# A macaron transformer block on eight cores: ring staging of 4608 columns, one opening transfer, value projection first, and the residual's root in heads 2 to 4

## The chip, the cores and the metric

The kernel runs on all 8 cores of one Trainium2 chip (trn2). Each core is an independent program on its own 128 rows of the output; no core sends anything to another. The metric is the device time in microseconds of the slowest core, lower is better. Each core has the engines TensorE (PE), VectorE (DVE), ScalarE (ACT) and GpSimd (POOL), and SyncE (SP), which here only issues transfers. They run side by side and wait for one another by semaphores that the kernel sets by hand.

## The reference, cut to what matters

```python
def ffn(x):                              # B, S, D = 4, 256, 256; 16 heads of 128; 16 experts, top 6, 176 wide
    h = rmsnorm(x, ln1_w)
    q, k, v = h @ wq, h @ wk, h @ wv     # (D, 2048) each
    attn = softmax(causal(q @ k.T / sqrt(128)))
    x = x + (attn @ v) @ wo
    t = rmsnorm(x, ln2_w)
    cw = renormalised top 6 of softmax(t @ gate_w.T)
    routed = sum over e of cw[:, e] * (silu(t @ eg_w[e].T) * (t @ eu_w[e].T)) @ ed_w[e].T
    shared = silu(t @ sg_w.T) * (t @ su_w.T) @ sd_w.T
    return x + routed + shared

x = x + 0.5 * ffn(layernorm(x))
x = x + linear_attention(layernorm(x))   # 16 heads of 16, cumulative sums over the tokens
x = x + 0.5 * ffn(layernorm(x))          # the same weights again
```

All data are float32.

## The kernel before, in words

A core owns one tile of 128 tokens of one of the four sequences. Because attention looks back, it also computes the first tile of that sequence: tile 0 is the past, tile 1 (`OWN`) its own. For an even core both are the same tile, with a mask that hides the past. The stages are a start (layer norm, RMS norm, transposes), the first attention (`attention(0)`, both tiles), the first MoE, the linear attention ("gla"), the second attention and the second MoE (own tile only).

Matrix products are made in two halves of each float32 value: a rounded high part and the low remainder. A product is three matmuls: high by low, high by high, low by high. So every weight has to be split after it has landed. `ORDER` lists the 104 weight pieces in the order of use; a piece is 128 partitions by 512 columns (attention) or up to 768 columns (MoE). SP loads piece n into one of `RAW = 4` places of `SLOT = 768` columns of the tile `raw` (L392 to L404), and waits ahead of piece n for `weight_ready` of piece n - 4. Then either ACT (`round_weights`, L470, at L477) or POOL (L418, for the pieces in `POOL_ROUNDS`) rounds the high part, and POOL subtracts to get the low part (L423) and counts `weight_ready`. POOL takes the pieces strictly in their order. `SCHEDULE` says at which point of its own program ACT rounds a piece: an attention piece three steps ahead of its use. ACT waits there until the piece has landed, and whatever stands behind it on ACT waits too.

The start: SP issues tile 0 of x, then the weights. ACT issues tile 1 of x, the identity, the norm weights (2 KB), the mask and the sums, in that order, and waits for identity and norm weights before a one-element exponential (L485) that loads its table. DVE makes the statistics of both tiles (L963), the inverse roots by `rsqrt` (L661, seven one-column steps a tile, L363 to L378), and the shift (L970). ACT makes Z (L596). TensorE, which has run 15 matmuls on zeros (`keep_warm`, L1091) to keep its clock up, waits for identity and norm weights too, transposes Z (L1109), and runs 5 more of them. ACT rounds the transposed tile (`hT_high`, L466, four pieces), DVE makes the low part (L698), and then a second root, `rsqrt(layer_norm)`, for the scale of the residual.

A head j of the first attention on TensorE: transpose the probabilities of j - 1, scores of j (L1156), query and key product of j + 1, context of j - 1 (L1055, L1066, L1072), a value product, the output product. DVE's program in step j: masked scores of j, low half of the transposed probabilities, normalise, low halves of Q/K, context and V, and in steps 2 and 3 in addition `residual(j - 2)`, one instruction of 128x256 from SBUF to SBUF (L684). The residual is not read before the end of the attention (L803). DVE handles its instructions in order, so the masked scores of j + 1 stand behind the residual.

```python
            if j in (2, 3) and j - 2 in QUERY_TILES[L]:
                residual(j - 2)
```

The names that matter: `raw_place` (L266) gives the place of a piece, `after` a wait that is left out for values of zero and less, `qk_high`/`qk_low`, `v_high`/`v_low` the two halves of a product, `zT_bank` the accumulator bank of a transposed tile.

## Time and profile before

| | us |
|---|---|
| median of 3 runs | 269.56 (269.09 to 271.46) |
| the profiled execution, its own time | 269.18 |
| span of its slowest core, core 4 | 267.4 |
| spans of the 8 cores | 264.1 to 267.4 |
| PE busy | 253.3 (95%) |
| DVE busy | 199.2 (74%) |
| POOL busy | 170.9 (64%) |
| ACT busy | 157.9 (59%) |
| DMA | 32.29 MB, mean 121 GB/s |

The span runs from the first to the last instruction of one core; the profiled execution's own time is 1.8 us more. Busy time is the time in which an engine had an instruction in work. In the timeline's rows, PE is the matmul and PEld the weight load of TensorE; "x4" says that so many instructions are merged into one row; the bracket at the end names how long the engine had been idle and what ended that. PE busy at 95% includes the matmuls on zeros.

### The profile page before, as it was taken

To read this page: it belongs to the slowest core of one execution; us is meant where nothing else is said; L and a number is where in the kernel's file an instruction comes from. 1 tells how busy PE (TensorE), PEld (TensorE's weight loads), DVE (VectorE), ACT (ScalarE), POOL (GpSimd) and SP (SyncE) were. 2 spreads that over 40 slices of the span, in tenths; PEclk is the share of its full clock that TensorE was granted. 3 is DMA by queue.
4 is the path that set the end of the run, shared out by engine and by line. 5 is a ranking of instruction groups with operands and counts; after the bars stand their busy time and mean duration, and the time that the engine had idled before them with its cause. 6 is when DMAs were issued, how large, how long until landed. Compare 5 with 4: busy or idle time off the path is not lost.

```text
span 267.4 us, 5569 instructions; the slowest of 8 cores (264.1 to 267.4 us)
## 1 busy us (share of the span) xinstructions
PE 253.3 (95%) x1847; PEld 230.7 (86%) x1847; DVE 199.2 (74%) x704; ACT 157.9 (59%) x405; POOL 170.9 (64%) x142
## 2 busy tenths in 40 slices
PE   8799898999998989999999998989999999999995
PEld 2589897999997679899999875578999999599995
DVE  4478886878787599555478988668888888578553
ACT  1677686687856476766446723136777776265551
POOL 1749797999975069989524835020999997067550
PEclk9999999999999999999999999999999999999999
DMA  6646565566573235665522340001345457125100
GB/s 136 197 119 156 154 148 168 152 158 197 160 225 100 59 105 138 192 197 162 153 81 78 105 136 0 0 6 36 119 139 167 162 150 211 46 66 173 58 0 20
DMA packets 16011, 32.29 MB, mean 121 GB/s; under 512 B 1904, under 2 KB 2672, under 8 KB 15984
## 3 DMA queue, kind: packets, MB, share of 16 engines
q1 hardware_dynamic: 15264, 31.41, 40.5%
q10 hardware_dynamic: 720, 0.53, 0.8%
q8 instruction: 15, 0.25, 0.4%
q14 instruction: 12, 0.10, 0.1%
HBM read 31.80 MB, written 0.13 MB: 119 GB/s over the span
## 4 chain that ended last, share of the span: by engine, by line
PE 48%; DVE 25%; ACT 9%; DMA 7%; POOL 7%; issue 3%; ACTq 0%; DVEq 0%
PE bank L1055 32%; ACT bank L507 4%; POOL ring_l L423 4%; PE bank L1200 3%; DMA raw<-att_dram 3%; DVE QK L717 3%; DVE work L752 3%; PE bank L1156 3%; DVE bank L735 2%; PE bank L1263 2%; DMA lnw<-ln_dram 2%; PE bank L1095 2%; DVE Vl L706 2%; DMA raw<-dn_dram 2%; DVE Cl L770 2%
## 5 line engine op out<-in xcount | busy, mean ns | idle before, releaser
L423 POOL TENSOR_TENSOR ring_l<-raw,ring_h 128x512 fp32r<-128x512 f32 (+1 forms) x82 | 115.1, 1417 | 58.2 <-ACT ring_h L477 56.6
L477 ACT ACTIVATE ring_h<-raw 128x512 fp32r<-128x512 f32 (+1 forms) x67 | 45.1, 690 | 4.0 <-DMA raw<-att_dram 3.9
L1055 PE MATMUL bank<-ring_h,hT 128*128 128x256 f32 (+1 forms) x200 | 35.9, 301 | 0.0
L507 ACT ACTIVATE bank<-bank,nmax 128x256 f32<-128x256 f32 (+1 forms) x48 | 19.7, 410 | 24.5 <-DVE nmax L735 24.5
L826 DVE SCALAR_TENSOR_TENSOR work<-work,bank 128x192 f32<-128x192 f32 (+2 forms) x54 | 15.7, 332 | 20.7 <-ACT work L562 20.6
L423 POOL TENSOR_TENSOR kept_l<-raw,kept_h 128x768 fp32r<-128x768 f32 (+3 forms) x18 | 29.7, 1663 | 0.8
L1055 PEld LDWEIGHTS bank<-ring_h,hT 128*128 128x128 f32 x200 | 30.2, 189 | 0.0
L1055 PE MATMUL bank<-hT,ring_h 128*128 128x256 f32 x192 | 28.4, 283 | 0.0
L1055 PE MATMUL bank<-kept_h,hT 128*128 128x384 f32 (+3 forms) x144 | 28.2, 317 | 0.0
L1095 PE MATMUL bank<-zeros 128*128 128x512 bf16 x85 | 24.7, 422 | 1.2 <-DVE zeros L959 1.2
L1055 PEld LDWEIGHTS bank<-hT,ring_h 128*128 128x128 f32 x192 | 25.2, 190 | 0.2 <-DVE hT L698 0.2
L1156 PE MATMUL bank<-QK 128*128 128x128 f32 (+1 forms) x144 | 24.9, 297 | 0.2 <-DVE QK L725 0.2
L1055 PEld LDWEIGHTS bank<-kept_h,hT 128*128 128x128 f32 x144 | 23.5, 188 | 0.0
L1055 PE MATMUL bank<-ring_l,hT 128*128 128x256 f32 (+1 forms) x100 | 22.2, 303 | 0.9 <-DVE Vl L706 0.9
L717 DVE TENSOR_TENSOR QK<-bank,QK 128x512 fp32r<-128x512 f32 (+2 forms) x48 | 20.8, 460 | 2.0 <-ACT QK L498 2.0
L569 ACT ACTIVATE PT<-bank 128x384 fp32r<-128x384 f32 (+1 forms) x27 | 12.6, 466 | 14.8 <-PE bank L1263 14.6
L562 ACT ACTIVATE work<-bank,half_rstd 128x384 f32<-128x384 f32 (+2 forms) x27 | 14.8, 551 | 10.9 <-PE bank L1055 9.8
L752 DVE TENSOR_SCALAR work<-bank,rinv 128x256 f32<-128x256 f32 (+1 forms) x48 | 19.6, 437 | 1.1
L418 POOL TENSOR_SCALAR ring_h<-raw 128x512 fp32r<-128x512 f32 x15 | 9.4, 624 | 16.8 <-PE bank L1055 11.2
L735 DVE CUSTOM_DVE_ANT_0 bank<-bank,mask 128x256 f32<-128x256 f32 (+1 forms) x48 | 17.7, 396 | 2.9 <-PE bank L1156 2.7
L498 ACT ACTIVATE QK<-bank 128x512 fp32r<-128x512 f32 (+1 forms) x32 | 17.4, 544 | 3.8 <-PE bank L1055 3.8
L1156 PEld LDWEIGHTS bank<-QK 128*128 128x128 f32 x144 | 19.1, 190 | 0.6 <-DVE QK L725 0.4
(161 smaller groups left out, 616.2 us busy)
## 6 DMA issues: line engine op xcount, KB each, us to landing
raw<-att_dram SPq DMA_DIRECT2D x68, 256.0 KB, 2.9
raw<-gu_dram SPq DMA_DIRECT2D x18, 384.0 KB, 3.2
raw<-dn_dram SPq DMA_DIRECT2D x10, 384.0 KB, 3.4
raw<-gu_dram SPq DMA_DIRECT2D x4, 256.0 KB, 2.8
raw<-dn_dram SPq DMA_DIRECT2D x2, 256.0 KB, 2.9
raw<-gu_dram SPq DMA_DIRECT2D x1, 368.0 KB, 4.2
raw<-gu_dram SPq DMA_DIRECT2D x1, 352.0 KB, 2.8
mask<-mask_dram ACTq DMA_DIRECT2D x1, 192.0 KB, 6.9
```

The source lines that it names most:

```text
L423: nc.gpsimd.tensor_tensor(lo, raw_place(n), hi.bitcast(F32), ALU.subtract)\
L477: nc.scalar.activation(place(piece)[0], raw_place(n), ACT.Copy).then_inc(act_rounded, 1)
L498: nc.scalar.activation(QKh[:, 512 * (g % 2):512 * (g % 2) + qkn], qk_bank(g)[:, 0:qkn], ACT.Copy).then_inc(qk_hi, 1)
L507: last = nc.scalar.activation(score_bank(g)[:, a:b], score_bank(g)[:, a:b], ACT.Exp, bias=nmax[:, q:q + 1], scale=-1.0, accum_out=rsum[:, ...
L562: nc.scalar.activation(tanh_t[u % 2][:, 0:width(u)], gate_bank(u), ACT.Tanh, scale=half_rstd[:, t:t + 1])\
L717: return v.tensor_tensor(QKl[:, a + o:a + o + n], qk_bank(g)[:, o:o + n], QKh[:, a + o:a + o + n].bitcast(F32), ALU.subtract)
L735: return v.tensor_tensor_reduce(out=score_bank(g)[:, a:b], in0=score_bank(g)[:, a:b], in1=added[:, a:b], scale=-SCALE, scalar=3.0e38, op0= ...
L752: last = v.tensor_scalar(probs[g % 2][:, a:b], score_bank(g)[:, a:b], rinv[:, q:q + 1], None, ALU.mult)
L826: made = [wrote(v.scalar_tensor_tensor(tanh_t[u % 2][:, o], tanh_t[u % 2][:, o], 1.0, gate_bank(u)[:, o], ALU.add, ALU.mult)) for o in halves]
L1055: last = nc.tensor.matmul(o, a, b, start=start and n == 0, stop=stop and n == len(hi + lo) - 1, skip_group_check=not (start and stop))
L1095: nc.tensor.matmul(idle[:, :], zeros[:, 0:P], zeros[:, :], start=True, stop=True)
L1156: last = nc.tensor.matmul(score_bank(g)[:, a:a + keys], part(qk, P * m, P)[q], part(qk, qn, keys)[k], start=n == 0, stop=q == 1, skip_grou ...
```

## The change

What it does:

1. `raw` becomes a ring of `STAGING = 4608` columns in place of four places of 768. `staging_places` lays the pieces one behind another and starts again at 0 where one does not fit. It gives each piece the last earlier piece whose columns it overwrites (or the one ten before it, whichever is later), and SP waits for that one. Counted from this table, a piece waits for the one 10 before it at first, then 7 or 8 before it in the first attention, 5 to 7 in the first MoE, 8 or 9 in the second attention. There are ten landing semaphores.
2. x comes in two transfers as before, but ACT's has tile 1, the identity and the norm weights side by side, 388 columns (`front`). The separate transfers of identity and norm weights are gone, so ACT issues three in place of five. The exponential waits for DVE's zeros. TensorE waits for `ld_front`.
3. The first value product comes ahead of the first Q/K product, in the order of the weights and on TensorE, ACT and DVE; it waits for the high parts of tile 0 only.
4. `keep_warm(15)` becomes `keep_warm(20)`; the `keep_warm(5)` behind the transposes is gone.
5. The root for the residual's scale leaves the start: its steps 0 and 1 are now in step 2 of the first attention, 2 and 3 in step 3, and 4 to 6 in step 4, for both tiles. The residuals go from steps 2 and 3 to 5 and 6 (in the second attention too, where `QUERY_TILES` leaves the one of step 6).

```diff
-RING, RAW = 8, 4
+RING, STAGING, LANDINGS = 8, 4608, 10
...
-    steps = [[("qk", 0), ("wv", 0)]]
+    steps = [[("wv", 0), ("qk", 0)]]
...
+ROOT_STEPS = {2: range(0, 2), 3: range(2, 4), 4: range(4, 7)}
...
+def piece_cols(piece):
+    return MOE_COLS[piece[2]][piece[3]] if piece[0] == "moe" else PIECE
+
+def staging_places():
+    at, freed_by, head = [], [], 0
+    for n, piece in enumerate(ORDER):
+        end = head + piece_cols(piece)
+        if end > STAGING:
+            head, end = 0, piece_cols(piece)
+        before = [m for m in range(n) if at[m] < end and at[m] + piece_cols(ORDER[m]) > head]
+        at.append(head)
+        freed_by.append(max([n - LANDINGS] + before))
+        head = end
+    return at, freed_by
...
-        X, Y, Z = (sb(n, TILES * D) for n in "XYZ")
+        front = sb("front", TILES * D + P + 2 * DC)
+        X = front[:, 0:TILES * D]
+        ident = front[:, TILES * D:TILES * D + P]
+        lnw = front[:, TILES * D + P:TILES * D + P + 2 * DC]
...
-        def zT_bank(k, t): return bank[4 if t else (6 if k == 3 else 5)][:, 0:D]
+        def zT_bank(k, t): return bank[4 if t else (6 if k in (0, 3) else 5)][:, 0:D]
...
-            sp.dma_start(cols(X, 0), x_in[:, 0, :]).then_inc(ld_x[0], 16)
+            sp.dma_start(cols(X, 0), x_in).then_inc(ld_past, 16)
             for n, piece in enumerate(ORDER):
-                if n >= RAW:
-                    sp.wait_ge(weight_ready, n - RAW + 1)
+                after(sp, weight_ready, FREED_BY[n] + 1)
...
-            act.dma_start(cols(X, 1), x_in[:, 1, :]).then_inc(ld_x[1], 16)
-            for dst, src in ((ident, ident_in), (lnw, ln_in)):
-                act.dma_start(dst[:, :], src).then_inc(ld_first, 16)
+            act.dma_start(front[:, D:], front_in).then_inc(ld_front, 16)
...
-            act.wait_ge(ld_first, 16 * 2)
-            nc.scalar.activation(ss[:, 0:1], lnw[:, 0:1], ACT.Exp)
+            act.wait_ge(zeroed, 1)
+            nc.scalar.activation(ss[:, 0:1], zeros[:, 0:1], ACT.Exp)
...
-                    if j in (2, 3) and j - 2 in QUERY_TILES[L]:
-                        residual(j - 2)
+                    if L == 0 and j in ROOT_STEPS:
+                        rsqrt(*(layer_norm(t) for t in range(TILES)), steps=ROOT_STEPS[j])
+                    if j in (5, 6) and j - 5 in QUERY_TILES[L]:
+                        residual(j - 5)
...
-            rsqrt(*(layer_norm(t) for t in range(TILES)))
             dve.wait_ge(ld_const, 16 * 2)
...
-                project_qk(0)
                 if L == 0:
-                    project_v(L, 0, 0)
+                    project_v(L, 0, 0, wait_hT_high(0, 0))
+                project_qk(0)
...
-            keep_warm(15, bank[0])
-            pe.wait_ge(ld_first, 16 * 2)
+            keep_warm(20, bank[0])
+            pe.wait_ge(ld_front, 16)
             transpose_z(0, 0)
             transpose_z(0, 1)
-            keep_warm(5, bank[0])
```

## Rows read from the trace of the kernel before

**Rows 1.** the spans and mean granted TensorE clocks of three cores.

```profile
core 0: 267.1 us, clock 0.994
...
core 4: 267.4 us, clock 0.998
core 5: 264.1 us, clock 1.000
```

**Rows 2.** timeline (start, us, engine), first hidden transposes: core 4, then core 5.

```profile
97.32 0.55 PE L1263 MATMUL bank<-ident,work 128*128 128x128 f32 x3 [0.53 <-DVE work L833]
...
94.47 0.55 PE L1263 MATMUL bank<-ident,work 128*128 128x128 f32 x3 [0.54 <-DVE work L833]
```

**Rows 3.** timeline of core 4's TensorE, the context's 128x128 matmul, one a head.

```profile
24.08 0.22 PE L1066 MATMUL bank<-PT,Vl 128*128 128x128 f32 x1
...
29.78 0.23 PE L1066 MATMUL bank<-PT,Vl 128*128 128x128 f32 x1
...
38.86 0.22 PE L1066 MATMUL bank<-PT,Vl 128*128 128x128 f32 x1
...
45.02 0.22 PE L1066 MATMUL bank<-PT,Vl 128*128 128x128 f32 x1
...
49.49 0.22 PE L1066 MATMUL bank<-PT,Vl 128*128 128x128 f32 x1
```

**Rows 4.** chain of waits of core 4 in order: start, us, what.

```profile
1.64 6.46 DMA lnw<-ln_dram
...
38.00 5.12 DMA raw<-att_dram
...
103.24 4.81 DMA raw<-dn_dram
```

**Rows 5.** timeline of core 4, all engines, the start.

```profile
1.18 6.35 PE L1095 MATMUL bank<-zeros 128*128 128x512 bf16 x15 [1.18 <-DVE zeros L959]
...
3.58 0.75 DVE L963 BATCH_NORM_STATS2 stats<-X 128x6 f32<-128x256 f32 x2 [2.41 <-DMA X<-x_dram]
...
6.63 0.34 DVE L970 TENSOR_SCALAR shift<-mv,scales 128x1 f32<-128x1 f32 x2
...
8.23 1.08 ACT L596 ACTIVATE Z<-X,shift,scales 128x256 f32<-128x256 f32 x2
...
8.96 0.84 PE L1109 MATMUL bank<-ident,Z 128*128 128x128 f32 x4 [1.43 <-ACT Z L596]
...
9.40 1.14 ACT L466 ACTIVATE hT<-bank,lnw 128x128 fp32r<-128x128 f32 x4
```

**Rows 6.** DMA issues of core 4: size, us from issue to landing.

```profile
ident<-ident_dram ACTq DMA_DIRECT2D x1, 64.0 KB, 5.2
```

**Rows 7.** timeline of core 4's POOL, the second weight's low half.

```profile
8.68 1.27 POOL L423 TENSOR_TENSOR ring_l<-raw,ring_h 128x512 fp32r<-128x512 f32 x1
```

**Rows 8.** timeline, the first scores: core 4, then core 5.

```profile
14.55 0.86 PE L1156 MATMUL bank<-QK 128*128 128x128 f32 x6
...
13.47 0.86 PE L1156 MATMUL bank<-QK 128*128 128x128 f32 x6
```

**Rows 9.** timeline of core 4, the root's first and last step, POOL beside.

```profile
11.14 2.54 POOL L423 TENSOR_TENSOR ring_l<-raw,ring_h 128x512 fp32r<-128x512 f32 x2 [1.20 <-ACT ring_h L477]
11.19 0.21 DVE L363 TENSOR_SCALAR rv<-mv 128x1 f32<-128x1 f32 x2
...
12.79 0.33 DVE L378 TENSOR_SCALAR scales<-rt,ry 128x1 f32<-128x1 f32 x2
```

**Rows 10.** timeline of core 4, the two residuals and POOL beside the first.

```profile
26.86 1.46 DVE L684 TENSOR_SCALAR Y<-X,mv,scales 128x256 f32<-128x256 f32 x1
26.87 2.58 POOL L423 TENSOR_TENSOR ring_l<-raw,ring_h 128x512 fp32r<-128x512 f32 x2
...
32.52 0.40 DVE L684 TENSOR_SCALAR Y<-X,mv,scales 128x256 f32<-128x256 f32 x1
```

**Rows 11.** the page's 40 slices of 6.7 us, POOL's busy tenths.

```profile
POOL 1749797999975069989524835020999997067550
```

More of the change, by code:

```diff
@@ L266, in raw_place, with landed @@
         def raw_place(n):
[L267 to L272 removed]
+            return raw[:, STAGED_AT[n]:STAGED_AT[n] + piece_cols(ORDER[n])]
+        def landed(eng, n):
+            eng.wait_ge(ld_raw[n % LANDINGS], 16 * (n // LANDINGS + 1))
+        ld_past, ld_front, ld_const = sem("ld_past"), sem("ld_front"), sem("ld_const")
+        ld_raw = [sem(f"ld_raw{s}") for s in range(LANDINGS)]
         stored = sem("stored")
@@ L597, in _ @@
                                      bias=shift[:, t:t + 1]).then_inc(z_ready, 1)
-            hT_high(0, 0)
-            hT_high(0, 1)
+            for t in range(TILES):
+                hT_high(0, t)
             round_weights("start", 0, 1)
@@ L1451 @@
         past = np.full((P, P), 0.0 if half else -1e30, np.float32)
-        own = {"x": np.stack([x[b, 0], x[b, half]], 1),
+        own = {"x": x[b, 0], "front": np.concatenate([x[b, half], beside_own], 1),
                "mask": np.concatenate([causal, past, causal], 1), "sums": sums}
@@ L1456 @@
     nc = bacc.Bacc("TRN2", target_bir_lowering=False, num_devices=CORES)
-    names = ("x", "att", "gu", "dn", "ln", "ident", "mask", "sums")
+    names = ("x", "front", "att", "gu", "dn", "mask", "sums")
     args = [nc.dram_tensor(n + "_dram", maps[0][n + "_dram"].shape, F32, kind="ExternalInput").ap()
```

35 lines of the change are left out of this document (16 added, 19 removed).

## The prediction

> **What bounds the kernel now.** Read the cores first [rows 1]. Core 4 is the slowest at 267.4 us, core 5 ends at 264.1, and core 0, at 267.1, is the one with the lower granted clock (0.994). The profiled execution took 269.18 us, so 1.8 us lie outside the span; the sum below is made against it. It lies 0.4 us under the median of 269.56.
>
> Next ask where two cores part. Core 4 transposes its first hidden unit of the MoE at 97.32, core 5 at 94.47 [rows 2]. From there to the end core 4 takes 170.1 us and core 5 169.6. So 2.85 of the 3.3 us between them arise before 97 us, in the start and the first attention, and 0.5 after it.
>
> In the first attention I follow one matmul that occurs once a head, the 128x128 one of the context [rows 3]. Two heads with nothing in the way are 4.47 us apart (45.02 to 49.49) and TensorE is never idle in them: that is its own work and the change leaves it. Two intervals are longer. From 24.08 to 29.78 are 5.70 us, 1.23 too much. From 38.86 to 45.02 are 6.16, 1.69 too much. Between them lie two intervals in 9.08 us, only 0.14 too much.
>
> The chain of waits [rows 4] names three transfers: the norm weights, on the way for 6.46 us until 8.10; an attention weight, 5.12 us from 38.00 on; a down weight of the MoE, 4.81 us from 103.24 on. The last two were issued only when POOL had freed one of four places.
>
> **The start.** DVE's statistics begin when x arrives at 3.58, and the shift is made at 6.97; ACT makes Z only at 8.23, because it waits for the norm weights [rows 4, 5]. TensorE turns Z from 8.96, 0.73 later.
>
> Now the second tile comes in one transfer with identity and weights, 1,552 bytes a partition in place of 1,024. Its landing is not in this trace. The lower bound is that of x (the second statistic could begin at 3.95 as now), the upper that of the identity, 1.16+5.2 = 6.36 [rows 6]. It is half again as large as the tile that lands in time, and first in its queue: I take 0.3 us of delay for DVE. Z then starts at 7.3, 0.9 earlier.
>
> TensorE does not get all of it. Fifteen keep-warm matmuls take 6.35 us, 0.42 each [rows 5]. Twenty end at 1.18+8.5 = 9.65, or near 8.6 if the last five run at the higher of the two clock levels, that is in half the time. With 8.6 the transposes come 0.36 us earlier. The V product needs the high parts of tile 0 only, two of the four roundings of 1.14 us [rows 5]: another 0.57. The Q/K product behind it needs the second weight, whose low half POOL ends at 9.95 [rows 7]; at 10.6 that is there. Sum for core 4: 0.95 earlier, bounds 1.6 (Z decides) and -0.6 (front at 6.36, turned from about 10.1). Core 5 starts its first scores 1.08 earlier than core 4 already, at 13.47 against 14.55 [rows 8]; for it I take nothing. Both then stand near 13.5. The five matmuls on zeros behind the transposes are gone, and the rounding leaves TensorE some 0.5 us of rest in their place; that costs nothing unless its clock falls, and then up to 2 us, since the next products would take twice their time; core 0's mean clock of 0.994 shows that it can [rows 1]. The table load and the exponential that ACT does ahead cost nothing: they hang on the zeros and end before Z. The mask and the sums are issued behind one transfer in place of three; POOL and DVE ask for them behind the first weights, and I price them at nothing, bound 0.5 if the nine weights now queued at once slow them.
>
> By one rule the second weight would be later. The Trainium skill ("DMA: Bandwidth & Descriptors", queues, rings and completion order) says that an engine takes turns between its queue rows packet by packet. Then the first weight shares its time with the mask and the second with the sums, larger packets than those of the identity and of the norm weights; an estimate by that page is up to 0.5 us less gain, and the identity's 5.2 us beside a weight agree with it.
>
> **Root and residual.** The root of the variances is 14 one-column instructions, from 11.19 to 13.12, 1.93 us, and hidden there behind TensorE's products [rows 9]. Now 4, 4 and 6 of them go into heads 2, 3 and 4. The residual goes from heads 2 and 3 to 5 and 6. What does a head forgive DVE? The first residual took 1.46 us and its interval lost 1.23; the second took 0.40 and its intervals lost 0.14 [rows 3, 10]. So about 0.25 us, and whatever is above it stops TensorE, which waits for the masked scores and for the low half of the probabilities queued behind.
>
> The first residual gives back 1.2. Its length has a cause: POOL began a subtraction at 26.87, two in 2.58 us, and DVE's instruction, begun at 26.86, ended when the first was over. Under the second, at 32.52, it took 0.40 [rows 10]. The Trainium skill says the same ("SBUF — State Buffer", who interferes with whom): DVE and GpSimd share one port pair, an exclusive lock held for a whole instruction; the trace agrees, 1.46 against 0.40.
>
> In the new place that speaks against the change. POOL's slices read 9, 7, 9, 9, 9 from 33 us on, where heads 5 and 6 lie [rows 11], so it is nearly always inside an instruction of 1.29 us, or by an estimate from its columns 1.9 for 768. A residual costs from 0.14 (POOL at rest) to 1.65 (1.9 less 0.25). Half an instruction on top of 0.40 is nearest: 0.7 each, 1.4 for both, bounds 0.3 and 3.3. The root costs 1.93 less three times 0.25, 1.2; bounds 0 (all of it fits between V's low half and the scores) and 1.93. Together 2.6 are added.
>
> **The staging.** 4608 columns hold nine attention pieces or six of 768 columns in place of four. The weight of 38.00 is then issued some three pieces of POOL earlier and lands in time: 1.7 back on core 4, nothing on core 5, bounds 0 and 1.7. Behind the attention core 4 loses 0.5 against core 5, the transfer of 103.24: 0.5 back, bounds 0 and 0.5. What is late next is POOL, whose work on weights nearly fills the heads; it serves core 5 at the full pace today, so I price it at nothing. SP gets a wait per piece as before, only for an older piece, and nothing else is queued there until the output. The other MoE stages and the second attention show no transfer in the chain. The second attention's one residual goes from its step 3 to its step 6, equal steps: nothing, bound 1.2 either way, as the first of [rows 10].
>
> **Sum.** Core 4: 267.4 - 0.95 - 1.2 - 1.7 - 0.5 + 2.6 = 265.65. Core 5: 264.1 - 1.2 + 2.6 = 265.5. Core 0 loses its slow start and ends with them, since twenty matmuls leave it no rest before Z. Slowest 265.65, plus 1.8: 267.4, which is 0.8% under the median. A measurement tells about 1% from no change: faster means under 266.9, slower over 272.3.
>
> **The rivals.**
> *The insertions are cheap* (0.33). POOL's gaps fall on the residuals, or the root fits in. For it: the 0.40 at 32.52 [rows 10]. Against: POOL's slices [rows 11]. Both residuals at 0.14 take 1.1 off, giving 266.3; the root hidden as well takes 1.2 more, 265.1.
> *The start gives nothing* (0.12). The front lands with the identity's 6.36, or the keep-warms run to 9.65. All cores then start about 1.5 later than forecast: 268.9. For it: the 64 KB of the identity took 5.2 us [rows 6]. Against: it is first in its queue.
> *The transfers bound, not the places* (0.07). Then the deeper ring changes nothing and core 4 keeps its 2.2 us: 269.6. For it: 5.12 us for 256 KB. Against: core 5 has no such stop.
> *DVE becomes the bound, slower than before* (0.08). If POOL's lock also holds the one-column steps, each of the seven paired steps waits half of 1.29 us: 4.5 more, 271.9. It decides once the insertions cost 4.8 in all instead of 2.6. For it: a residual is the same operation, a TENSOR_SCALAR from SBUF to SBUF, and one of the two was held [rows 10]. Against: in the old place the steps took 1.93 us while POOL subtracted from 11.14 on [rows 9]. The Trainium skill ("SBUF — State Buffer", who interferes with whom) lists this operation among those that can take the pair; for one column the trace speaks against it [rows 9].
>
> **How the numbers follow.** The forecast has 0.40. It holds 266.4 to 268.6, its own bounds of start and residual against each other. Faster by over 1% are nearly all of the first rival: 0.34 with a little of the forecast. Slower by over 1% is half of the last: 0.04. The rest, 0.62, is within 1%. Range 265.2 to 269.7: it leaves out the last rival and the ends of the others.
>
> **What would show it.** Z at 7.3 and the transposes between 7.9 and 8.6 on all cores; first scores near 13.5. The interval of the context matmul that took 6.16 us on core 4 has no wait for a transfer in it; longer than 4.47 are those where the root stands (by 0.3 to 0.6) and those at the residuals. Residual instructions well over 0.40 that end with a POOL instruction. No wait of ACT for an attention weight in heads. The first hidden unit at about 95.7 on all cores, and 169.6 behind it. Wrong it would be if ACT still waits for transfers, if the heads with the root keep 4.47, or if the part behind 97 us moves.

## The result: 0.6% faster

The changed kernel takes 268.87 us (median of 22 executions, 267.93 to 270.44). The kernel before, run beside it, took 271.01. The ratio is 0.9942, with a 95% interval of 0.9924 to 0.9960. Ratios, and the counts of executions below, leave out executions in a slower state of the chip, as 286.24 and 294.58 us of the kernel before; the medians keep them. Put on the 269.56 us from which the forecast started, that is 268.0 us. The forecast was 267.4, or 0.8% less, with 265.2 to 269.7 as its range. The sign came out, and with this many executions a drop under one per cent can be told from no change. But the median lies 1.5 us above the 267.4, and the terms of the sum did not come out as forecast. The start failed, in what it gives and in what the clock takes from it. The first residual would have come back by the staging alone, and two costs had the wrong size. These errors partly cancelled.

The profiled execution took 268.18 us, 1.8 more than the span of its slowest core, as before. Three rows of its list of cores (core, span, mean granted TensorE clock):

```profile
core 0: 265.1 us, clock 1.000
...
core 3: 266.4 us, clock 0.994
core 4: 264.5 us, clock 1.000
```

Core 4, the slowest of before at 267.4 [rows 1], now ends 2.9 us earlier, more than forecast. The slowest is now core 3, and it is the one with the lower clock.

**Behind the attention all cores take the same time.** The first hidden transposes, in the timelines of cores 0, 3 and 4 (start in us, duration in us, engine, line):

```profile
95.53 0.55 PE L1289 MATMUL bank<-front,work 128*128 128x128 f32 x3 [0.54 <-DVE work L861]
...
96.82 0.55 PE L1289 MATMUL bank<-front,work 128*128 128x128 f32 x3 [0.52 <-DVE work L861]
...
94.92 0.55 PE L1289 MATMUL bank<-front,work 128*128 128x128 f32 x3 [0.53 <-DVE work L861]
```

From there to the end all three take 169.6 us. Core 4 took 170.1 before [rows 2]. On core 4 the MoE transfer's stop is gone; on these cores the rest of the kernel takes what it took on core 5 before.

**The heads are the same on every core now.** The timeline of core 0's TensorE shows the context matmul of [rows 3], which has moved to line 1092:

```profile
20.40 0.22 PE L1092 MATMUL bank<-PT,Vl 128*128 128x128 f32 x1
...
23.45 0.22 PE L1092 MATMUL bank<-PT,Vl 128*128 128x128 f32 x1
...
28.23 0.22 PE L1092 MATMUL bank<-PT,Vl 128*128 128x128 f32 x1
...
33.12 0.22 PE L1092 MATMUL bank<-PT,Vl 128*128 128x128 f32 x1
...
38.27 0.22 PE L1092 MATMUL bank<-PT,Vl 128*128 128x128 f32 x1
...
43.12 0.22 PE L1092 MATMUL bank<-PT,Vl 128*128 128x128 f32 x1
...
47.72 0.22 PE L1092 MATMUL bank<-PT,Vl 128*128 128x128 f32 x1
...
52.18 0.22 PE L1092 MATMUL bank<-PT,Vl 128*128 128x128 f32 x1
```

After the first short interval (3.05) the steps are 4.78, 4.89, 5.15, 4.85, 4.60, and then 4.46. All eight cores show these within 0.03. Above the bare 4.47 that is 0.31, 0.42 and 0.68 where the root stands, 1.41 in all, and 0.38 and 0.13 where the residuals stand, 0.51 in all. No interval has a stop for a transfer any more; before, core 4 had one of 1.69. On the page, ACT's rest ahead of its weight roundings is 1.4 us in the whole kernel, and on core 3 all of it lies in the start:

```profile
L504 ACT ACTIVATE ring_h<-raw 128x512 fp32r<-128x512 f32 (+1 forms) x67 | 45.3, 694 | 1.4 <-DMA raw<-att_dram 1.4
```

What lengthens the heads stands directly ahead of the masked scores (line 761). The timeline of core 0, DVE and the POOL instructions that matter:

```profile
26.26 2.53 POOL L450 TENSOR_TENSOR ring_l<-raw,ring_h 128x512 fp32r<-128x512 f32 x2
26.37 0.21 DVE L391 TENSOR_SCALAR rv<-mv 128x1 f32<-128x1 f32 x2
26.55 0.22 DVE L394 TENSOR_SCALAR ry<-rv 128x1 int32<-128x1 int32 x2
26.80 0.30 DVE L761 CUSTOM_DVE_ANT_0 bank<-bank,mask 128x128 f32<-128x128 f32 x1
...
35.86 0.33 DVE L403 TENSOR_SCALAR ry<-rt,ry 128x1 f32<-128x1 f32 x2
36.11 0.45 DVE L397 TENSOR_SCALAR rt<-rv,ry 128x1 f32<-128x1 f32 x2
36.47 0.33 DVE L406 TENSOR_SCALAR scales<-rt,ry 128x1 f32<-128x1 f32 x2
36.84 0.30 DVE L761 CUSTOM_DVE_ANT_0 bank<-bank,mask 128x128 f32<-128x128 f32 x1
...
40.22 2.60 POOL L450 TENSOR_TENSOR ring_l<-raw,ring_h 128x512 fp32r<-128x512 f32 x2
...
41.00 0.65 DVE L710 TENSOR_SCALAR Y<-front,mv,scales 128x256 f32<-128x256 f32 x1
41.69 0.30 DVE L761 CUSTOM_DVE_ANT_0 bank<-bank,mask 128x128 f32<-128x128 f32 x1
...
45.85 0.41 DVE L710 TENSOR_SCALAR Y<-front,mv,scales 128x256 f32<-128x256 f32 x1
```

Six root instructions delay the scores of head 4 by 0.98 us (35.86 to 36.84), of which 0.68 reaches TensorE. The root's steps keep their old length although POOL subtracts at the same time, from 26.26 on. The first residual takes 0.65: it starts inside the first of POOL's two subtractions and ends just after the point where that one ends (40.22 + 1.3 = 41.52).

**The start gave nothing to the slowest core.** The timeline of core 3, where the loss is:

```profile
6.73 0.62 POOL L445 TENSOR_SCALAR ring_h<-raw 128x512 fp32r<-128x512 f32 x1 [6.30 <-DMA raw<-att_dram]
6.95 1.09 ACT L622 ACTIVATE Z<-front,shift,scales 128x256 f32<-128x256 f32 x2 [3.33 <-DVE shift L998]
7.69 0.84 PE L1135 MATMUL bank<-front,Z 128*128 128x128 f32 x4 [0.66 <-ACT Z L622]
8.84 0.48 PE L1081 MATMUL bank<-ring_l,hT 128*128 128x256 f32 x2 [0.30 <-ACT hT L493]
10.78 0.75 PE L1081 MATMUL bank<-hT,ring_l 128*128 128x256 f32 x2 [0.81 <-POOL ring_l L450]
11.33 1.48 PE L1081 MATMUL bank<-hT,ring_h 128*128 128x256 f32 x6
...
15.22 0.86 PE L1182 MATMUL bank<-QK 128*128 128x128 f32 x6
```

Z stands at 6.95 and its transposes at 7.69, earlier than the 7.3 and 7.9 forecast. Then TensorE rests 0.30 us for the high part of hT and 0.81 us for the low half of the second weight, and its first scores come at 15.22, where core 4's come at 13.29. What the clock did meanwhile is in the stretches of 1 us of core 3 (stretch, length, busy us and count of PE, PEld, DVE, ACT and POOL, then the granted clock, the DMA share and GB/s):

```profile
10.00:11.00 1.00, 0.22 (x1) 0.25 (x2) 0.00 (x0) 0.11 (x1) 1.00 (x2) 0.90 1.04 295
11.00:12.00 1.00, 1.00 (x6) 1.00 (x7) 0.00 (x0) 0.69 (x2) 0.87 (x1) 0.50 1.02 358
...
13.00:14.00 1.00, 1.00 (x7) 1.00 (x6) 0.00 (x0) 0.30 (x1) 0.67 (x2) 0.50 1.03 256
14.00:15.00 1.00, 1.00 (x10) 1.00 (x10) 0.67 (x1) 0.30 (x1) 0.00 (x0) 0.89 0.86 268
```

From 11 to 14 us the clock is at the lower of its two levels, 1.2 in place of 2.4 GHz. It fell in a stretch where TensorE was busy for 0.22 us. The six matmuls that begin at 11.33 take 1.48 us here; core 0's eight of the same product take 1.12.

Core 3 is the earliest of the eight to make Z. The others make it up to 1.25 us later (8.20 on core 5), so that the mean is 7.56 where it was 7.79 before, and four cores rest 0.66 to 1.17 us ahead of their transposes. First scores come at 14.18 on the mean of the eight, at 14.25 before. One part of what is missing lies at the very beginning. These rows are from the timelines of core 5, the kernel before and the changed one:

```profile
3.12 0.75 DVE L963 BATCH_NORM_STATS2 stats<-X 128x6 f32<-128x256 f32 x2 [1.96 <-DMA X<-x_dram]
...
4.84 0.75 DVE L991 BATCH_NORM_STATS2 stats<-front 128x6 f32<-128x256 f32 x2 [3.68 <-DMA front<-x_dram]
```

DVE begins its statistics at 4.17 us on the mean of the eight cores, at 3.42 before. The profiles of all eleven kernels here with the opening transfer have 3.93 to 4.39 there, the three without it 3.42 to 3.66. What DVE waits for is SP's tile of x, which the change left as large as it was. Why it lands later beside the larger transfer was not taken apart.

The fallen clock is no accident of one execution. Every execution lists span and clock of each core. In 21 of the 22 executions of the changed kernel at least one core has a mean clock under 0.997, and in all 21 the slowest core is such a one. The median span of a core with its clock whole is 265.3 us; the median of the slowest core is 267.1. The kernel before is much the same: 265.4 and 267.4, with a fallen clock in 25 of the 27 executions made beside the first four experiments. But there it fell at another place. The timeline of core 0 of the kernel before, transposes of Z:

```profile
9.30 1.09 PE L1109 MATMUL bank<-ident,Z 128*128 128x128 f32 x4 [2.45 <-ACT Z L596]
```

TensorE had rested 2.45 us ahead of Z, and its clock was at 0.61 from 9 to 10 us and at 0.50 until 12. The long rest does not decide alone: core 2 of the same execution rested 2.78 us and kept its clock. The change shortened these rests, to at most 1.17 us, and opened new ones behind the transposes.

**Two cores, added up.** Core 4: first scores 14.55 to 13.29, 1.26 less; the excess of the heads over 4.47 from 3.07 to 1.92, 1.15 less; MoE 0.5 less. Together 2.9, which is 267.4 to 264.5. Core 3: first scores 13.41 to 15.22, 1.8 more; the excess of the heads from 1.55 to 1.92, 0.4 more. Together 2.2, which is 264.2 to 266.4. Both sums close.

### The profile page after: what moved, and what is told of

Its sections match the earlier page's. It is cut to its first block, busy times and chain, and to the rows that moved or that the text cites. A ratio compares the mean times of both kernels' runs of the same rounds, so it can differ in the third digit from the quotient of the medians.

```text
span 266.4 us, 5571 instructions; the slowest of 8 cores (264.5 to 266.4 us)
## 1 busy us (share of the span) xinstructions
PE 253.6 (95%) x1847; PEld 231.9 (87%) x1847; DVE 198.0 (74%) x704; ACT 157.9 (59%) x405; POOL 170.6 (64%) x142
## 4 chain that ended last, share of the span: by engine, by line
PE 51%; DVE 30%; ACT 9%; POOL 3%; issue 3%; DMA 2%; SPq 0%; DVEq 0%; ACTq 0%
PE bank L1081 36%; ACT bank L532 5%; DVE QK L743 4%; DVE work L778 4%; PE bank L1226 3%; DVE bank L761 3%; PE bank L1289 3%; PE bank L1182 3%; DVE Vl L732 2%; DVE Cl L796 2%; DMA raw<-att_dram 2%; DVE Cl L793 2%; PE bank L1121 2%; PE bank L1193 2%; DVE work L861 1%
## 5 line engine op out<-in xcount | busy, mean ns | idle before, releaser
L1081 PE MATMUL bank<-hT,ring_h 128*128 128x256 f32 x192 | 29.0, 289 | 0.0
L1081 PEld LDWEIGHTS bank<-hT,ring_h 128*128 128x128 f32 x192 | 26.1, 197 | 0.0
L1121 PE MATMUL bank<-zeros 128*128 128x512 bf16 x85 | 23.0, 400 | 1.2 <-DVE zeros L987 1.2
L1081 PE MATMUL bank<-hT,ring_l 128*128 128x256 f32 x96 | 19.8, 291 | 0.8 <-POOL ring_l L450 0.8
```

Of the source, the lines that this page charges most:

```text
L1081: last = nc.tensor.matmul(o, a, b, start=start and n == 0, stop=stop and n == len(hi + lo) - 1, skip_group_check=not (start and stop))
L1121: nc.tensor.matmul(idle[:, :], zeros[:, 0:P], zeros[:, :], start=True, stop=True)
```

## The experiments

All times are medians, and ratios are to the kernel before on the same chip. The right-hand columns come from the spans and clocks of each core in each execution. They tell what the kernel does and what the clock adds.

| kernel | us | ratio, 95% | slowest core | core at whole clock | executions with a core under 0.997 |
|---|---|---|---|---|---|
| changed | 268.87 | 0.9942 (0.9924 to 0.9960) | 267.1 | 265.3 | 21 of 22 |
| 1 staging only | 267.76 | 0.9954 (0.9932 to 0.9976) | 265.95 | 263.5 | 12 of 12 |
| 2 start only | 268.8 | 0.9988 (0.9965 to 1.0011) | 267.0 | 265.1 | 10 of 12 |
| 3 root and residual only | 269.92 | 1.0022 (0.9998 to 1.0046) | 268.1 | 265.9 | 12 of 12 |
| 4 changed, root in the start | 266.39 | 0.9901 (0.9870 to 0.9933) | 264.6 | 263.4 | 3 of 6 |
| 5 changed, with fillers | 267.95 | 0.9958 (0.9932 to 0.9984) | 266.15 | 265.4 | 2 of 12 |
| 6 changed, mask and sums late | 267.06 | 0.9909 (0.9874 to 0.9944) | 265.3 | 264.6 | 4 of 12 |
| 7 = 4 and 5 | 266.5 | 0.9890 (0.9851 to 0.9929) | 264.7 | 263.8 | 3 of 11 |
| 8 = 4, 6 and four fillers | 265.67 | 0.9837 (0.9791 to 0.9883) | 263.85 | 263.4 | 0 of 6 |
| 9 = 8, residual in heads 2, 3 | 265.43 | 0.9849 (0.9811 to 0.9887) | 263.65 | 263.2 | 0 of 6 |
| 10 = 8, Q/K first | 265.99 | 0.9882 (0.9837 to 0.9927) | 264.2 | 263.6 | 1 of 6 |
| 11 = 8, two fillers | 265.44 | 0.9851 (0.9810 to 0.9893) | 263.65 | 263.2 | 0 of 6 |
| 12 = 9 and 11 | 265.52 | 0.9815 (0.9788 to 0.9842) | 263.7 | 263.0 | 0 of 5 |

The chip's level varies between sets of runs: the kernel before read 271.01, 269.23 (1 to 4), 269.69 (5 to 8), 269.4 (9 to 11) and 270.54 (12). Compare within a set, or by ratios.

### 1 to 3: the parts alone

**1, the staging ring alone** on the kernel before:

```diff
-RING, RAW = 8, 4
+RING, STAGING, LANDINGS = 8, 4608, 10
-                if n >= RAW:
-                    sp.wait_ge(weight_ready, n - RAW + 1)
+                after(sp, weight_ready, FREED_BY[n] + 1)
```

> Only the ring staging of 4608 columns on the kernel before. Theory A (four places were the cause of the stops in the first attention): no interval of the context matmul is longer than 4.47 us except the ones of the residual (5.70 and 4.60), on any core, and ACT waits for no weight after the start; the slowest core gains up to 1.7 us of span, the median 0.5 to 1.5 us. Rival B (the transfers themselves bound): single intervals of 4.7 to 6.2 us stay on some cores and the median stays within 0.3 us. Of the start: if the nine weights queued at once hold up the first one, POOL's first rounding, at 4.5 to 6.3 us on the eight cores before, comes about 1.2 us later, as in the changed kernel; if it is the mask and the sums that do it, it stays where it was.

Measured: 0.9954, and 263.5 us for a core at whole clock, 1.9 less than before. The ring alone gives as much as the whole change, within the intervals. The intervals are 3.05, 4.49, 4.61, 4.47 and so on, on all cores. The surprise is head 2: 4.49 instead of 5.70, with the residual still in it. The timeline of core 0 says why:

```profile
26.13 0.41 DVE L707 TENSOR_SCALAR Y<-X,mv,scales 128x256 f32<-128x256 f32 x1
...
26.30 2.65 POOL L446 TENSOR_TENSOR ring_l<-raw,ring_h 128x512 fp32r<-128x512 f32 x2
```

The residual begins 0.17 us ahead of POOL's subtraction and takes 0.41. In [rows 10] it began 0.01 ahead and took 1.46. First weights land as early as before, though nine are queued at once: POOL's first rounding begins at 5.43 us on the mean of the eight cores, at 5.65 before. The clock fell on a core in every execution. In the profiled one it fell on cores 3 and 6, which had rested 2.39 and 2.09 us ahead of Z.

**2, the start alone** (one front transfer, V first, twenty keep-warms; root and residual in their old places, four staging places):

> Only the new start (one opening transfer, value projection first, 20 matmuls on zeros and none behind the transposes) with the four old places, the root in the start and the residual in heads 2 and 3. Theory A (the mask and the sums now travel beside the first two weights and delay them): POOL's first rounding comes at 6.2 to 7.4 us as in the changed kernel, TensorE waits 0.3 to 0.9 us for POOL before the first Q/K product on most cores, first scores between 13.3 and 14.5 us, and on one or two cores TensorE's granted clock falls to about half at 10 to 12 us, which puts their first scores near 15.2 us; the slowest core then gains nothing: median within 0.5 us of the kernel before. Rival B (the queued weights delay them): with four places POOL's first rounding is back at 4.5 to 6.3 us, no wait for POOL, first scores near 13.3 us, median 1 us faster.

Measured: 0.9988, not to be told from no change. POOL's first rounding moved to 6.57 on the mean, 0.9 later, and cores 3, 6 and 7 wait 0.41 to 0.64 us for it. Two cores of this kernel show the same head 2 with and without the stall. First core 0, timeline of ACT, DVE and POOL:

```profile
24.27 0.63 ACT L485 ACTIVATE ring_h<-raw 128x512 fp32r<-128x512 f32 x1 [0.58 <-DMA raw<-att_dram]
...
25.55 1.49 DVE L691 TENSOR_SCALAR Y<-front,mv,scales 128x256 f32<-128x256 f32 x1
25.58 2.59 POOL L431 TENSOR_TENSOR ring_l<-raw,ring_h 128x512 fp32r<-128x512 f32 x2
```

Then core 6:

```profile
24.73 0.63 ACT L485 ACTIVATE ring_h<-raw 128x512 fp32r<-128x512 f32 x1 [0.45 <-DMA raw<-att_dram]
...
26.00 0.40 DVE L691 TENSOR_SCALAR Y<-front,mv,scales 128x256 f32<-128x256 f32 x1
...
26.19 2.62 POOL L431 TENSOR_TENSOR ring_l<-raw,ring_h 128x512 fp32r<-128x512 f32 x2
```

Core 0 has 5.72 us in head 2, core 6 has 4.51. ACT waited for a weight on both, 0.58 and 0.45 us. ACT's rounding of V stands behind that, then V's low half and the residual on DVE. POOL does not wait with them: on both cores it begins its pair where its own subtraction before ends. So 0.13 us more of waiting moved the residual from 0.19 us ahead of POOL to 0.03 ahead, and it took 1.49 in place of 0.40. The kernel before shows the same on all its cores. ACT waited 0.54 to 1.03 us there. On seven of them the residual began between 0.09 us ahead of POOL's subtraction (core 2, it took 1.54) and 0.43 behind its start (core 6, 1.03), and ended some 0.16 us after that subtraction. So head 2 takes 5.70 to 5.73 us on these seven, whatever the transfer's delay was. A late transfer became 1.2 us because it pushed the residual under POOL's subtraction.

**3, root and residual alone** on the kernel before:

```diff
+                    if L == 0 and j in ROOT_STEPS:
+                        rsqrt(*(layer_norm(t) for t in range(TILES)), steps=ROOT_STEPS[j])
-                    if j in (2, 3) and j - 2 in QUERY_TILES[L]:
-                        residual(j - 2)
+                    if j in (5, 6) and j - 5 in QUERY_TILES[L]:
+                        residual(j - 5)
-            rsqrt(*(layer_norm(t) for t in range(TILES)))
```

> Only the root moved into heads 2 to 4 and the residuals into heads 5 and 6, on the kernel before. Theory A (each head forgives DVE a fixed 0.15 to 0.25 us and whatever is above stops TensorE): the intervals behind the first are 4.77, 4.89, 5.15, 4.85, 4.60 on undisturbed cores, 1.9 us lost in all against 1.36 before; the median is 0.5 us slower. Rival B (the root and the residual cost nothing where they are, the long intervals of the changed kernel have another cause such as the weights): the intervals are 4.47 but for the residuals, and the median is 0.8 us faster.

Measured: 1.0022, not to be told from no change; the intervals are those of theory A. Heads 4.75, 4.90, 5.15, 4.86, 4.61, and transfer stops besides (6.09 on core 6). The residuals cost the same 0.38 and 0.13 with the old staging, so their low price does not come from the ring. Head 2 has lost its 5.70 here too, with four places: 4.75 on core 4 with the root's 0.3 in it.

### 4: the root back in the start

```diff
-ROOT_STEPS = {2: range(0, 2), 3: range(2, 4), 4: range(4, 7)}
+ROOT_STEPS = {}
             hT_low(0, 1)
+            rsqrt(*(layer_norm(t) for t in range(TILES)))
```

> The changed kernel with the root back in the start, behind the low parts of the transposed tiles; residuals stay in heads 5 and 6. Theory A: the three intervals of heads 2 to 4 fall from 4.77, 4.89 and 5.15 to 4.47 to 4.55, 1.4 us in all on every core, while the first scores do not move, because DVE is idle for 2.4 us there; median 1.2 to 1.5 us under the changed kernel, 2.5 to 3 us under the kernel before. Rival B (in the new start DVE has no rest for 14 instructions, since the value product comes first): first scores 1 us later, nothing gained.

Measured: 0.9901, already better than the changed kernel. Heads 2 to 4 are back at 4.47; the first scores stay between 13.3 and 14.4, so the root costs nothing in the start. A core at whole clock gains 1.9 us (265.3 to 263.4). The heads give 1.70 of it: the root's 1.41, and 0.29 because the residual of head 5 now falls elsewhere: on core 0 it begins at 39.26, 0.36 us before POOL's subtraction then in work ends, and takes 0.51 (interval 4.55). The other 0.2 lies within the scatter of the start.

### 5 to 7: the two causes in the start

**5, TensorE kept busy:** two matmuls on zeros behind the transposes of Z, four behind the first V product.

```diff
             transpose_z(0, 1)
+            keep_warm(2, bank[0])
...
                     project_v(L, 0, 0, wait_hT_high(0, 0))
+                    keep_warm(4, bank[1])
                 project_qk(0)
```

> The changed kernel with six matmuls on zeros added in the start: two behind the transposes of Z, four behind the first V product. Theory: the slowest core is set by a clock that falls to its lower level between 10 and 15 us, because TensorE rests or does little there (core 3 of the changed kernel: granted clock 0.50 in 11 to 14 us, first scores at 15.22 against 13.3 to 14.4 elsewhere, span 266.4 against 265.3). With the rests filled no core's mean clock is under 0.997, the slowest span is about 265.6, and the time 268.0 to 268.3, some 0.7 us under the changed kernel. The fillers themselves (0.2 us each at the higher level) add at most 0.3 to the first scores of cores whose first weight is there in time. Rival: the fall comes from what TensorE did before Z, or from the chip and not from the rests; then cores with a mean clock under 0.995 stay as frequent (21 of 22 runs) and the time is that of the changed kernel, 268.9, or up to 0.5 more.

Measured: the clock is whole in 10 of 12 executions in place of 1 of 22. The slowest core is 0.75 us above a core at whole clock, where it was 1.8 above in the changed kernel. In time the two can't be told apart by ratio (0.9958 against 0.9942, intervals overlapping): first scores come 5.84 to 5.87 us after the transposes on every core. In the changed kernel it is 5.15 to 6.12 on the seven cores whose clock held, in experiment 6 without fillers 5.06. So the fillers take most of what the clock gives. The rival, that the rests have nothing to do with the fall, would have left 21 in 22.

**6, the mask and the sums out of the way:**

```diff
                 sp.dma_start(raw_place(n), source).then_inc(ld_raw[n % LANDINGS], 16)
+                if n == 2:
+                    for dst, src in ((mask, mask_in), (sums_raw, sums_in)):
+                        sp.dma_start(dst[:, :], src).then_inc(ld_const, 16)
...
-            for dst, src in ((mask, mask_in), (sums_raw, sums_in)):
-                act.dma_start(dst[:, :], src).then_inc(ld_const, 16)
```

> The changed kernel with the mask and the sums issued by SP behind the third weight instead of by ACT behind the front transfer. Theory: these two share packets with the first two weights and delay them; without them POOL begins its first rounding at 4.5 to 6.3 us (mean 5.6 as before the change, against 6.9 with it), TensorE waits for no weight before the first Q/K product, and the first scores come near 13.3 on cores at full clock. The slowest core still has a fallen clock if the wait for the high part of hT is enough for it; if the wait for the weight was what let it fall, the slowest span is 265.3 and the time 267.6. Rival: the nine weights queued at once are what delays the first one; then POOL begins at 6.9 as in the changed kernel and nothing else moves.

Measured: 0.9909. POOL's first rounding begins at 5.03 us on the mean (4.29 to 5.80) instead of 6.90 (6.19 to 7.41). The timeline of core 3:

```profile
4.63 0.62 POOL L448 TENSOR_SCALAR ring_h<-raw 128x512 fp32r<-128x512 f32 x1 [4.21 <-DMA raw<-att_dram]
...
7.35 1.27 POOL L453 TENSOR_TENSOR ring_l<-raw,ring_h 128x512 fp32r<-128x512 f32 x1
...
7.95 0.84 PE L1136 MATMUL bank<-front,Z 128*128 128x128 f32 x4 [0.60 <-ACT Z L623]
9.08 0.50 PE L1082 MATMUL bank<-ring_l,hT 128*128 128x256 f32 x2 [0.29 <-ACT hT L496]
...
10.06 0.40 PE L1082 MATMUL bank<-hT,ring_l 128*128 128x256 f32 x2
...
13.01 0.86 PE L1183 MATMUL bank<-QK 128*128 128x128 f32 x6
```

The Q/K product starts at 10.06 without a rest. One row of its stretches shows the microsecond in which the clock of the changed kernel fell:

```profile
10.00:11.00 1.00, 1.00 (x10) 1.00 (x10) 0.18 (x1) 0.50 (x2) 0.86 (x1) 1.00 0.88 285
```

From transpose to first scores six cores take 5.05 to 5.09; core 7 takes 5.23, and core 4, whose second weight was late, waits 0.62 for it and takes 5.84. The rest before hT (0.29) is still there on all of them, and the clock fell in 4 of 12 executions. The rival, nine weights queued at once, is refuted here and by experiment 1.

**7, root in the start and fillers:**

> The changed kernel with the root of the variances back in the start (before the constants are awaited), and the six matmuls on zeros of the run before last. Theory of the falling clock: the slowest span is that of a core at full clock, 263.8 to 264.2 (266.4 us measured for the root in the start alone, where half of the runs had a core with a fallen clock), and the time 266.0. Rival: fillers give nothing; 266.4, or up to 266.8 if they delay the first products.

Measured: 266.5 against 266.39 for experiment 4. The theory's 266.0 missed. Fallen clocks were already rarer in 4 (3 of 6), they are 3 of 11 here, and the six fillers delay every core.

### 8 to 12: put together

**8:** root in the start, mask and sums late, two fillers at each of the two places.

> The changed kernel with the root in the start, mask and sums issued by SP behind the third weight, and four matmuls on zeros (two behind the transposes of Z, two behind the first V product). If both theories hold (packets shared with the mask delay the first weight; rests let the clock fall), every core has its first scores at 13.3 to 13.6, spans are 263.2 to 263.6 and the time is 265.4 to 265.7. If only one holds it is about 266.0 to 266.4.

Measured: 265.67, ratio 0.9837, and no core under 0.997 in any execution. First scores follow the transposes by 5.41 to 5.44 us on all eight cores.

**9, the residual back in heads 2 and 3:**

> The quickest kernel so far (265.67 us: staging of 4608 columns, root in the start, mask and sums issued behind the third weight, four matmuls on zeros) with the residual back in heads 2 and 3. Theory: the first residual stood in head 2 for 1.46 us only because ACT had waited 0.59 us for an attention weight, so that the high part of V, V's low half and the residual came late and the residual began with POOL's subtraction, not ahead of it. With the staging ring it begins some 0.2 us ahead of the subtraction and takes 0.40: head intervals of 4.49 and 4.61, together 0.16 over the bare 4.47, where the places in heads 5 and 6 cost 0.23. The time stays within 0.2 us of 265.7. Rival: the lock meets the residual in head 2 wherever POOL has a pair of subtractions there; then head 2 takes 5.6 to 5.7 and the time is 266.8.

Measured: 265.43. Head 2 takes 4.49 to 4.51 and head 3 4.60 on all cores; nothing in heads 5 and 6. With the ring the old place is as good as the new, 0.17 against 0.24 in all.

**10, Q/K first again**, order of weights, products and readings turned back:

> The quickest kernel so far with the first Q/K product ahead of the first value projection, as before the change: the order of the two weights, of TensorE's products and of ACT's and DVE's readings is turned back, and the four matmuls on zeros stand together behind the transposes. Theory of the prediction: the value projection needs the high parts of tile 0 only, two of four roundings, so that the order with V first gains 0.57 us; first scores come 5.9 to 6.0 us after the first transpose instead of 5.43, and the time is 266.1 to 266.3. Rival: with V first TensorE only does earlier what it then waits for at the Q/K product (the second weight's low half, or ACT, which reads V before Q and K); then the first scores stay 5.4 to 5.6 after the transpose and the time is 265.7.

Measured: 265.99, 5.47 to 5.51 us from transpose to scores. The four fillers cost nothing here: on core 3 they end at 9.76 and the high parts of hT, for which Q/K must wait, at 9.80. With V first and no filler behind it (11) the path is 5.02 to 5.08. So V first is worth 0.43 us when the second weight is there. Next to kernel 8 the difference is only 0.07, since there two fillers behind V took 0.37 of it; 5.5 is what the rival expected, not the theory's 5.9. In the profiled execution two cores (2 and 3) lost another 2.5 us to a granted clock of 0.81 to 0.84 from 237 us on, in a stretch where TensorE did not rest. That is the 1 of 6 in the table and not the fall of the start; no other execution of the kernel shows it, and the median does not hang on it.

**11, the two fillers behind V dropped:**

> The quickest kernel so far without the two matmuls on zeros behind the first V product; the two behind the transposes stay. Theory: these two stand in a rest that is there anyway (0.28 to 0.35 us before the high part of hT) and cost nothing, while those behind V delay the Q/K product by about 0.25 us and guard nothing when the weight is there in time. First scores 5.1 to 5.2 us after the first transpose instead of 5.43, no core under a mean clock of 0.997, time 265.4. Rival: the clock still falls in some runs, as it did in 4 of 12 with no matmul on zeros at all; then the time is 265.7 or more.

Measured: 265.44, 5.02 to 5.08 us to the first scores, clock whole in all six. Two fillers, in a rest that was there anyway, are enough.

**12, everything together:**

```diff
-ROOT_STEPS = {2: range(0, 2), 3: range(2, 4), 4: range(4, 7)}
+ROOT_STEPS = {}
+                if n == 2:
+                    for dst, src in ((mask, mask_in), (sums_raw, sums_in)):
+                        sp.dma_start(dst[:, :], src).then_inc(ld_const, 16)
-                    if j in (5, 6) and j - 5 in QUERY_TILES[L]:
-                        residual(j - 5)
+                    if j in (2, 3) and j - 2 in QUERY_TILES[L]:
+                        residual(j - 2)
+            rsqrt(*(layer_norm(t) for t in range(TILES)))
             transpose_z(0, 1)
+            keep_warm(2, bank[0])
```

> Everything that measured well together: the changed kernel with the root of the variances back in the start, the residual back in heads 2 and 3, mask and sums issued by SP behind the third weight, and two matmuls on zeros between the transposes of Z and the first value projection. Two kernels that each lack one of these steps took 265.43 and 265.44 us. Theory: the two steps add up, 0.07 in the heads and 0.35 in the start against the kernel of 265.67, so the span of a core falls to 262.5 to 263.3 and the time is 265.2 to 265.4; heads 2 and 3 take 4.50 and 4.60, first scores come 5.06 us after the first transpose. Rival: the two are within the noise of one another and the time is 265.5 to 265.7.

Measured: 265.52, ratio 0.9815 (0.9788 to 0.9842). The heads and the start are as forecast (4.50 and 4.60; 5.06 to 5.08 on seven cores, while core 1 waited 0.71 us for its second weight and took 5.93), yet the time is that of 9 and 11: the rival. What now spreads the cores is when Z is made: the transposes begin between 7.91 and 9.25 us, and core 5, the latest, is the slowest at 263.8. This kernel is 1.9% faster than the one before and, comparing two ratios from different sets, 1.3% faster than the changed one.

## Why the prediction failed, point by point

The step that failed is the start. It was to bring the first scores to 13.5 on every core and to leave every clock whole. The first scores came at 14.2 on the mean and at 15.22 on the slowest core, whose clock fell. That a core at whole clock still ends at 265.3, where 265.65 and 265.5 were forecast, is luck: the residuals cost 0.9 less than forecast, and the start is 0.7 later.

**The start, forecast 0.95 less: this step failed.** Its first half held on some cores only. Z came at 6.95 on core 3 and at 7.39 on core 4, where 7.3 was forecast for all, but at 7.9 to 8.2 on cores 2, 5 and 7. The term that was too small is DVE's delay of 0.3: its statistics begin 0.75 later on the mean. The front, by the page's list of DMA issues (tile, queue, count, size, us to landing), needs 3.0 us on core 3, and up to 4.3 on cores 5 and 7:

```profile
front<-front_dram ACTq DMA_DIRECT2D x1, 194.0 KB, 3.0
```

As forecast the table load left the path. The end of the twenty matmuls on zeros, 7.03 to 8.63, decided the transposes on core 6 (by 0.6 us) and hardly on others. V first is worth 0.43 us where nothing else is late (forecast 0.57). The half that failed is "POOL and DVE ask for them behind the first weights, and I price them at nothing": the mask and the sums move POOL's first rounding 1.25 us later (5.65 to 6.90 on the mean), and five of eight cores then rest 0.3 to 0.9 us before the Q/K product. Without them it begins at 5.03. In the first scores that costs 0.1 to 1.1 us: they come 5.15 to 6.12 us after the transposes on the cores whose clock held, 5.06 without the two transfers. On the worst cores the price lies above the bound of 0.5 as well. Which of the two transfers costs how much was not taken apart. The Trainium skill ("DMA: Bandwidth & Descriptors", queues, rings and completion order) says that an engine takes turns between its queue rows packet by packet. Experiments 1, 2 and 6 agree in direction: nine weights in the same queue cost the first nothing, the mask and the sums in another queue cost it 0.9 to 1.9 us (5.65 to 6.57 in experiment 2, 6.90 to 5.03 in 6). The estimate of up to 0.5 that the prediction took from it was too small for the slowest cores.

**"Twenty matmuls leave it no rest before Z", so core 0 loses its slow start: this step failed too.** Core 0 did lose it. But four of the eight cores rest before Z all the same (core 3 for 0.66 us, core 5 for 1.17), and core 3 rests again behind it. On core 3 the twenty took 5.86 us and not the 7.4 of the forecast: more of them ran at the higher level. In the median the slowest core is 1.8 us above a core at whole clock, as it was 2.0 above before. The sentence on the removed fillers, "that costs nothing unless its clock falls, and then up to 2 us", named the right price and I put it at zero: it belonged in the sum, since it holds in 21 of 22 executions. I had read core 0's 0.994 as one core's accident. A maximum over eight cores turns a fall that strikes a quarter of them into the rule.

**The first residual gives back 1.2: right amount, half of the cause.** I put [rows 10] down to the lock alone. Experiments 1, 9 and 12, where ACT waits for no transfer there, show the residual in its old place at 0.40 with an interval of 4.49 to 4.51. So the late transfer belongs to the cause. Either cure is enough, the staging (experiment 1) or the move (experiment 3). The sum has the 1.2 once, but beside the staging the move earned nothing and cost the places in heads 5 and 6. The Trainium skill ("SBUF — State Buffer", who interferes with whom) says that the holder keeps the pair for its whole instruction, and the traces agree: the residuals that were held ended some 0.16 us after POOL's subtraction. The Trainium skill also says there that whoever issues first gets the pair. By the recorded starts that is not so here: residuals begun 0.01, 0.03 and 0.09 us ahead of POOL's instruction took 1.46, 1.49 and 1.54, and those begun 0.15 to 0.19 ahead took 0.40 or 0.41.

**The residuals in heads 5 and 6, forecast 1.4: mis-sized, measured 0.51.** That POOL "is nearly always inside an instruction" came from tenths of slices 6.7 us long, and from slices ahead of heads 5 and 6: the one from 40 to 47 us reads 7. In its timeline POOL starts its pairs at 40.22 and 44.73, and rests 1.92 us ahead of the second; the residuals fall into the end of one instruction (0.65) and hardly meet the other (0.41). A head repeats with a fixed phase, so the cost is one number, not a mean over phases.

**The root, forecast 1.2: right mechanism, measured 1.41.** The 14 instructions in three groups take 2.15 us on DVE (0.43, 0.74, 0.98), where the forecast had the 1.93 of the undivided root. The heads forgave 0.12, 0.32 and 0.30 of them, 0.25 on the mean, as forecast.

**Staging, forecast 1.7 and 0.5 on core 4: right.** No interval waits for a transfer, and 169.6 us behind the attention on each core. As a fact of the whole kernel it was underrated: six of eight cores had stops of their own in heads 5 to 12, 0.2 to 1.7 us each, and all eight had the 1.1 to 1.2 of head 2.

**The rivals.** "The start gives nothing" came true in its effect, by another way: the front landed by 5.1 us on every core and not at 6.36, but x landed later than before, and so did the weight. "The insertions are cheap" is true of the residuals only. DVE's lock on the one-column steps did not happen: 0.21 to 0.45 a pair under POOL's subtraction, as in [rows 9]. In sum, core 3's first scores came 1.7 us later than the forecast 13.5, the residuals cost 0.9 less and the root 0.2 more. That is 1.0 too much against the 265.5 forecast for a core like it, and it ended at 266.4.

## What to carry to other kernels

Put first what the first product needs: a transfer that is issued early on another queue can take a microsecond from it, even if it is small and wanted much later. When the metric is the slowest of eight cores, read the clock of every core in every execution, and place a few cheap matmuls where TensorE must wait anyway; behind the wait they only cost. Work that is free beside a pipeline's fill is not free inside a head whose critical path runs through the same engine, and a stall beside a shared port is to be judged by what made the two instructions meet.

## What the hardware showed that I had not expected

- A difference of 0.06 us in the start of DVE's residual against POOL's subtraction changes its length from 0.40 us (begun 0.15 us ahead, experiment 1) to 1.54 (begun 0.09 ahead, core 2 of the kernel before), and the head by 1.2 us.
- TensorE's clock fell to its lower level on core 3 of the changed kernel after rests of 0.66, 0.30 and 0.81 us, and stayed there for more than 3 us. Core 1 of the same execution rested 0.54 and 0.94 us and kept its clock. In the kernel before it fell after a rest of 2.45 us and held after one of 2.78. What decides is open.
- Two matmuls on zeros in a rest of 0.3 us cost nothing in the first scores (5.06 us from the transposes in experiments 6 and 11). With two or four of them, late mask and sums and the root in the start, no core's clock fell in 23 executions (8, 9, 11 and 12); with late mask and sums alone it fell in 4 of 12, with the root in the start alone in 3 of 6. The runs do not tell how much of that is the root's place.
